# Update stage of a graph network: the vector terms in two buffers, rows copied ahead of turns, contractions issued two at a time into the column halves of TensorE

## The chip, the cores and the metric

One Trainium2 chip, one of its cores. The metric is the device time of one execution of the whole program, in microseconds (us), median of three executions. Lower is better.

## What is computed

Two layers of a graph network over 6,250 nodes and 106,250 edges. Each node has 64 scalars and 32 vectors of 3 components. The change lies wholly in the node update at the end of the second layer. There `xs`, `xv` are a node's aggregated-input features after layer norm and ReLU, and `a0`, `a1` are the sums of the messages of its edges (scalars and vectors):

```python
u0 = jnp.einsum('nu,nv,uvw->nw', xs, a0, Wu_ss) * INV64 + jnp.einsum('nui,nvi,uvw->nw', xv, a1, Wu_vv) * (INV_SQRT3 * INV32)
u1 = jnp.einsum('nu,nvi,uvw->nwi', xs, a1, Wu_sv) * INV_SQRT2048 + jnp.einsum('nui,nv,uvw->nwi', xv, a0, Wu_vs) * INV_SQRT2048
...
return node_features + upd
```

Everything else (norms, the edge network, gathers and scatters of the edges, both segment sums) is the same in both kernels.

## The kernel before, in words

`build` runs three things in order. `prepare_stage` makes tables. `fused_pass` handles all edges of both layers in a hardware loop and leaves three tables of message sums. Then `update_stage` (from L1266) computes the formulas above. It starts at about 2,890 us of the trace, after all edges are done, and shares nothing in time with the edge stage.

`update_stage` takes the 6,250 nodes in 50 **blocks** of 125 nodes, and the blocks in 13 **chunks** of 4 (`NB`; the last chunk has 2 blocks). Each chunk has 24 **steps** (`OPS`), so each block has 6 (`PERIOD`). Each engine runs its own list, written out as a loop over chunks `c` and steps `h`; semaphores tie the lists together. `at` is the step within the block, 0 to 5. What one step holds:

- **TensorE** (PE): `copy_rows` (L1486) spreads node vectors `parts` over 128 partitions into the PSUM tile `rep`. `contract` (L1495) multiplies the product tile `prod` by a slice of `w_vv` and adds it into the PSUM tile `total`: 24 of them make the `Wu_vv` term of a chunk, 500 nodes wide, 64 outputs. Even chunks use partitions 0 to 63 of `total`, odd chunks 64 to 127 (`totals`). Then one fill: `scalar_matrix` (L1507, four a block, at 0, 2, 3 and 5) or `vector_matrix` (L1521, two a block, at 1 and 4). Each fill is two fp32 matmuls that take 64 partitions each, the two row halves of the array. Four steps of each chunk (12, 15, 18, 21) also have `turn_sums` (L1462), which transposes the next chunk's sums, and step 9 has `turn_total` (L1473), which transposes the finished total of the chunk before. Both write the same PSUM tile as `vector_matrix` (`M_AT` of `ym`), so they wait until VectorE has read it.
- **VectorE** (DVE): `product` (L1601) multiplies `rep` by `a_v` into `prod`, a ring of 3. `vector_terms` (L1570, six a block) multiplies the `vector_matrix` result into `terms`. Two each (k = 0 and 1) are made for each component i. `reduce` (L1581, three a block) and `reduce_scalars` (L1589) finish the sums. Once a chunk `close_scalars` and `close_all` (L1608 to L1621) write the result.
- **GpSimd** (POOL): `halve` adds the k = 0 and k = 1 terms of a component (L1365 to `half` or `whole`) and, for the first two components, halves again into `quarter` (L1372). `halve_scalars` (L1378) does the same for `y_terms`. `add_tables` (L1355) adds the three message tables of a coming chunk.
- **ScalarE** (ACT): `scale` (L1429) drains each `scalar_matrix` result in 16 small operations, into `y_terms`. `turned_sums` and `total_rows` (L1411, L1418) copy the transposes and the total out of PSUM, `widen` (L1396, L1399) repeats sums.

The tile `terms` has one copy. So VectorE may write component i of block n with k = 0 only when GpSimd has added up component i of block n-1 (the wait on `halved`). GpSimd in turn starts block n when its first k = 1 term is there (the wait on `terms`, `6 * n + 3 + i + 1`).

```python
if k == 0 and n > 0:
    dve.wait_ge(q["halved"], 3 * n + i - 2)
...
copy_rows(OPS * c + h + 1)
contract(OPS * c + h)
```

`rep` has one copy as well: a row copy waits for the product before it, and a product for its row copy.

Of the kernel before, what the change touches and what calls it, by code (L numbers as in the profile page):

```python
# [9 lines left out]
ALU = mybir.AluOpType  # L10
# [4 lines left out]
TE, TB = 128, 125  # L15
# [1247 lines left out]
def update_stage(nc, a, d, sb_in, ps_in, sems, u, ident, N):  # L1263


    q = sems("upd_", "loaded0 loaded1 sums0 sums1 chain a_wide turned a_t m y drained rep prod done "  # L1266
                     "total_t total terms halved quartered reduced y_halved y_reduced summed out stored0 stored1")
    NB, OPS = 4, 24
    NC = NB * TB
    BLOCKS, CHUNKS = N // TB, -(-N // NC)  # L1270
    PERIOD = OPS // NB
    YV, PAIRS, QUARTERED = 8, 4, 2


    FILLS = (("y", 0), ("m", 0), ("y", 1), ("y", 2), ("m", 1), ("y", 3))
# [2 lines left out]
    with ExitStack() as ctx:  # L1278
# [3 lines left out]
        a_v = sb_in(ctx, "a_v", [128, 2, 3, NC])  # L1282
        sums = sb_in(ctx, "sums_in", [TB, 2, TABLES, NB, C])
        a_wide = sb_in(ctx, "a_wide", [TB, NB, 2 * S + 12 * V])
        prod = sb_in(ctx, "prod", [128, 3, NC])
        terms = sb_in(ctx, "terms", [TB, 3, V, 2, V])
        half, whole = sb_in(ctx, "half", [TB, V, V]), sb_in(ctx, "whole", [TB, V, V])
        quarter = sb_in(ctx, "quarter", [TB, QUARTERED, V, V // 2])
        y_terms, y_half = sb_in(ctx, "y_terms", [TB, 2, S, S]), sb_in(ctx, "y_half", [TB, S, S // 2])
# [23 lines left out]
        def all_loaded(engine, c):  # L1313
            if c > 0:
                engine.wait_ge(loaded[c % 2], CHUNK_LOADS * ((c - 1) // 2 + 1))

        def totals(c):

            return slice(S * (c % 2), S * (c % 2) + S)

        with nc.Block() as block:  # L1321
            @block.sync
# [25 lines left out]
            @block.gpsimd  # L1348
            def _(pool):
                def add_tables(c):  # L1350
                    par, n = c % 2, blocks(c)
                    pool.wait_ge(sums_in[par], 32 * TABLES * (c // 2 + 1))
                    for k in range(1, TABLES):
                        pool.wait_ge(q["chain"], (TABLES - 1) * c + k - 1)
                        pool.tensor_tensor(sums[:, par, 0, 0:n, :], sums[:, par, 0, 0:n, :], sums[:, par, k, 0:n, :],  # L1355
                                           ALU.add).then_inc(q["chain"], 1)

                def halve(n, i):
                    k = 3 * n + i
                    to = half if i < QUARTERED else whole  # L1360
                    pool.wait_ge(q["terms"], 6 * n + 3 + i + 1)
                    pool.wait_ge(q["quartered"], QUARTERED * n + min(i, QUARTERED))
                    if n > 0 and i >= QUARTERED:
                        pool.wait_ge(q["reduced"], k - 2)
                    pool.tensor_tensor(to[:, :, :], terms[:, i, :, 0, :], terms[:, i, :, 1, :], ALU.add) \  # L1365
                        .then_inc(q["halved"], 1)
                    pool.wait_ge(q["halved"], k + 1)
                    if i >= QUARTERED:
                        return
                    if n > 0:  # L1370
                        pool.wait_ge(q["reduced"], k - 2)
                    pool.tensor_tensor(quarter[:, i, :, :], half[:, :, 0:V // 2], half[:, :, V // 2:V], ALU.add) \  # L1372
                        .then_inc(q["quartered"], 1)

                def halve_scalars(n):
                    pool.wait_ge(q["drained"], PAIRS * (n + 1))
                    pool.wait_ge(q["y_reduced"], n)
                    pool.tensor_tensor(y_half[:, :, :], y_terms[:, n % 2, :, 0:S // 2], y_terms[:, n % 2, :, S // 2:S],  # L1378
                                       ALU.add).then_inc(q["y_halved"], 1)

                for n in range(BLOCKS):
                    if n % NB == 0 and 0 < n // NB < CHUNKS - 1:
                        add_tables(n // NB + 1)
                    for i in range(3):
                        halve(n, i)
                    if n == 0 and CHUNKS > 1:
                        add_tables(1)
                    halve_scalars(n)

            @block.scalar  # L1390
            def _(act):
# [22 lines left out]
                def total_rows(c):  # L1414
                    act.wait_ge(q["done"], OPS * (c + 1))
                    act.wait_ge(q["total"], c)
                    n = TB * blocks(c)
                    act.activation(total_t[totals(c), 0:n], total[totals(c), 0:n], ACT.Copy).then_inc(q["total_t"], 1)  # L1418

                def scale(n, pair):  # L1420

# [14 lines left out]
                for c in range(CHUNKS):  # L1436
                    following = c + 1 < CHUNKS
                    for h in range(OPS):
                        b, at = divmod(h, PERIOD)
                        if following and h in TURNS:  # L1440
                            turned_sums(c + 1, TURNS[h])
                        if b < blocks(c) and FILLS[at][0] == "y":
                            scale(NB * c + b, FILLS[at][1])
                        if h == 0 and c > 0:
                            total_rows(c - 1)
                        if h == WIDEN_AT and following:
                            widen(c + 1)
# [3 lines left out]
            def _(pe):  # L1451
# [14 lines left out]
                def turn_total(c, fills, turns):  # L1466

                    pe.wait_ge(q["total_t"], c + 1)
                    pe.wait_ge(q["terms"], 3 * fills)
                    pe.wait_ge(q["a_t"], turns)  # L1470
                    at = totals(c)
                    for b in range(blocks(c)):
                        mm = pe.transpose(turned[0:TB, S * b:S * b + S], total_t[at, TB * b:TB * b + TB], ident[at, at])  # L1473
                    mm.then_inc(q["total"], 1)

                def copy_rows(g):
# [9 lines left out]
                    pe.matmul(rep[:, 0:n], sel_v[:, k, :], parts[:, c % 2, i, 0:n], start=True, stop=True) \  # L1486
                        .then_inc(q["rep"], 1)

                def contract(g):
                    c, h = divmod(g, OPS)  # L1490
                    n = TB * blocks(c)
                    if h == 0 and c >= 2:
                        pe.wait_ge(q["total_t"], c - 1)
                    pe.wait_ge(q["prod"], g + 1)
                    pe.matmul(total[totals(c), 0:n], w_vv[:, h % 8, :], prod[:, g % 3, 0:n], start=(h == 0),  # L1495
                              stop=(h == OPS - 1)).then_inc(q["done"], 1)

                def scalar_matrix(n, pair):

# [25 lines left out]
                for r in range(4):  # L1525
                    turn_sums(0, r, 0)
                copy_rows(0)
                fills, turns, closed = 0, 4, 0
                for c in range(CHUNKS):
                    for h in range(OPS):  # L1530
                        b, at = divmod(h, PERIOD)
                        copy_rows(OPS * c + h + 1)
                        contract(OPS * c + h)
                        if b < blocks(c):
                            kind, k = FILLS[at]
                            if kind == "y":
                                scalar_matrix(NB * c + b, k)
                            else:
                                vector_matrix(NB * c + b, k, turns, closed)
                                fills += 1  # L1540
                        if c > 0 and h == TOTAL_AT:
                            turn_total(c - 1, fills, turns)
                            closed += 1
                        if c + 1 < CHUNKS and h in TURNS:
                            turn_sums(c + 1, TURNS[h], fills)
                            turns += 1
                turn_total(CHUNKS - 1, fills, turns)

            @block.vector
            def _(dve):  # L1550
# [7 lines left out]
                def vector_terms(n, piece):  # L1558

                    c, b = divmod(n, NB)  # L1560
                    k, i = divmod(piece, 3)
                    if i == 0:
                        dve.wait_ge(q["m"], 2 * n + k + 1)
                    if k == 0 and n > 0:
                        dve.wait_ge(q["halved"], 3 * n + i - 2)
                    if k == 0 and i == 0:
                        all_loaded(dve, c)
                        dve.wait_ge(q["chain"], (TABLES - 1) * (c + 1))
                    source_i = (sums[:, c % 2, 0] if k == 0 else h_node[:, c % 2])[:, b, S + V * i:S + V * i + V]
                    dve.tensor_tensor(terms[:, i, :, k, :],  # L1570
                                      ym[0:TB, M_AT, :, :].rearrange("p h (w v) -> p (h w) v", v=V),
                                      spread(source_i, 1, V), ALU.mult).then_inc(q["terms"], 1)

# [18 lines left out]
                def product(g):  # L1592
# [3 lines left out]
                    n = TB * blocks(c)  # L1596
                    dve.wait_ge(q["a_t"], 4 * c + 2 + h // 8)
                    dve.wait_ge(q["rep"], g + 1)
                    if g >= 3:
                        dve.wait_ge(q["done"], g - 2)  # L1600
                    dve.tensor_tensor(prod[:, g % 3, 0:n], rep[:, 0:n], a_v[:, c % 2, h // 8, 0:n], ALU.mult) \  # L1601
                        .then_inc(q["prod"], 1)

                def close_scalars(c):
# [18 lines left out]

                add_first_tables()
                product(0)
                for c in range(CHUNKS):
                    for h in range(OPS):
                        product(OPS * c + h + 1)
# [95 lines left out]
```

## Time and profile before

| what | value |
|---|---|
| time, median of 3 runs | 3810.89 us (3799.52 to 3815.01) |
| the profiled execution, its own time | 3799.3 us |
| its span, first to last instruction | 3797.2 us |
| mean granted TensorE clock over the span | 0.804 of 2.4 GHz |
| busy share of the span: PE, DVE, ACT, POOL | 87%, 63%, 48%, 78% |
| PE LDWEIGHTS | 58% |
| longest groups of the update stage: L1495 PE, L1365 POOL, L1378 POOL | 335.1, 235.6, 226.1 us |
| DVE terms L1570 with `sums_in` (k = 0), idle before them | 46.7 us, most of it for POOL `whole` |

Times are from the start of the span. A row of the timeline gives the start, the duration, the engine, the line, the operation with its tiles, how many instructions were merged (x), and in brackets how long the engine sat idle before it and what released it. "issue" there stands for time in which no releaser was found in the profile, although the program may have had a wait. Records of one engine overlap a little, so the time that an instruction really takes from its engine is read from start to start. A fp32 matmul has two records, so a `scalar_matrix` or `vector_matrix` shows x4. A row of the windows view has the stretch, its length, the busy time and count of PE, PE weight loads, DVE, ACT and POOL, then the mean granted TensorE clock (1.00 is 2.4 GHz, 0.50 is 1.2 GHz), the DMA share and GB/s.

### The profile page before, as it was taken

How to read it: one execution, taken by the hardware profiler on the slowest of the kernel's cores; microseconds unless marked ns; L12 is line 12 of the kernel's file. 1: busy time of each engine (PE TensorE's matmuls, PEld its weight loads, DVE VectorE, ACT ScalarE, POOL GpSimd, SP SyncE). 2: the span in 40 equal slices, each digit the busy share in tenths (PEclk: the TensorE clock that was granted, in tenths of full speed). 3: DMA queues.
4: the chain of work that ended last, by engine and by line, in shares of the span. 5: the costliest groups of instructions: out<-in, count | busy, mean ns of one | idle time of the engine just before them, and what ended most of it. 6: DMA issues, size and time to landing. Idle time of an engine off the chain costs nothing. (4 is left out here: it accounts for less than half of the span.)

```text
span 3797.2 us, 72440 instructions
## 1 busy us (share of the span) xinstructions
PE 3285.3 (87%) x17542; PEld 2217.1 (58%) x17542; DVE 2408.0 (63%) x5803; ACT 1836.1 (48%) x6535; POOL 2964.1 (78%) x2003
## 2 busy tenths in 40 slices
PE   6888888888988998988989887989885898888987
PEld 4567777777767777776767776777662222222222
DVE  5466655565555555555555555565643888888888
ACT  4244433334333333434434343344334888888886
POOL 1458888888888888888888888888875888888887
PEclk9998777677787667777777777676856999999998
DMA  9446656566665655665566566665663111111110
GB/s 258 127 107 120 117 113 116 105 115 116 115 110 114 116 105 113 114 117 112 112 110 116 109 114 110 112 112 107 121 111 64 27 37 43 27 37 43 30 28 15
DMA packets 409888, 369.76 MB, mean 97 GB/s; under 512 B 72902, under 2 KB 364517, under 8 KB 409236
## 3 DMA queue, kind: packets, MB, share of 16 engines
q0 software_dynamic: 159552, 136.26, 25.7%
q1 hardware_dynamic: 246388, 216.53, 22.1%
q10 hardware_dynamic: 3552, 12.34, 0.9%
q8 instruction: 169, 2.77, 0.3%
q14 instruction: 227, 1.86, 0.2%
HBM read 238.50 MB, written 126.42 MB: 96 GB/s over the span
## 5 line engine op out<-in xcount | busy, mean ns | idle before, releaser
L768 POOL DMA_INDIRECT sums<-msg_late,idx_now x831 | 1355.8, 1631 | 269.6 <-issue 218.3
L756 POOL DMA_INDIRECT gathered<-table,src_i x831 | 848.2, 1021 | 357.3 <-issue 273.7
L1137 PEld LDWEIGHTS acc<-hot,msg 128*96 128x96 f32 (+1 forms) x6680 | 888.1, 211 | 180.6 <-issue 144.5
L1137 PE MATMUL acc<-hot,msg 128*96 128x64 f32 (+1 forms) x6680 | 933.0, 296 | 0.0
L1025 ACT ACTIVATE msg_late<-msg_ps 128x160 f32<-128x160 f32 x831 | 248.9, 300 | 1293.9 <-PE msg_ps L1163 1213.6
L1429 ACT ACTIVATE y_terms<-ym,sums_in 125x64 f32<-125x64 f32 x3200 | 680.2, 464 | 129.0 <-PE ym L1507 128.3
L822 DVE TENSOR_TENSOR msg<-w_ps,gathered 128x256 f32<-128x256 f32 x418 | 176.9, 423 | 836.3 <-DMA gathered<-table,src_i 525.4
L1163 PE MATMUL msg_ps<-window,turned_sb 80*128 80x160 f32 x1662 | 522.9, 405 | 71.9 <-ACT turned_sb L1031 48.6
L1156 PE MATMUL turned_ps<-same,hot_late 128*80 128x128 f32 x1662 | 402.7, 332 | 0.0
L1163 PEld LDWEIGHTS msg_ps<-window,turned_sb 80*128 80x128 f32 x1662 | 335.5, 247 | 100.3 <-ACT turned_sb L1031 72.6
L1113 PE MATMUL w_ps<-fc,hid 64*128 64x224 f32 x1672 | 345.1, 497 | 48.8 <-DVE msg L826 46.4
L1365 POOL TENSOR_TENSOR half<-terms 125x1024 f32<-125x1024 f32 x100 | 235.6, 2356 | 140.5 <-DVE terms L1570 133.3
L826 DVE TENSOR_TENSOR msg<-w_ps,gathered 128x288 f32<-128x288 f32 x836 | 339.0, 447 | 0.0
L1495 PE MATMUL total<-prod,w_vv 128*64 128x500 f32 (+1 forms) x624 | 335.1, 620 | 0.0
L1156 PEld LDWEIGHTS turned_ps<-same,hot_late 128*80 128x80 f32 x1662 | 315.3, 194 | 3.4
L1113 PEld LDWEIGHTS w_ps<-fc,hid 64*128 64x128 f32 x1672 | 159.3, 232 | 183.2 <-issue 175.3
L1601 DVE TENSOR_TENSOR prod<-rep,a_v 128x500 f32<-128x500 f32 (+1 forms) x312 | 203.3, 652 | 74.2 <-issue 56.6
L1031 ACT ACTIVATE turned_sb<-turned_ps 80x128 f32<-80x128 f32 x831 | 224.9, 271 | 34.2
L1378 POOL TENSOR_TENSOR y_half<-y_terms 125x2048 f32<-125x2048 f32 x50 | 226.1, 4521 | 3.8
L1507 PE MATMUL ym<-w_ss,hs_t_in 64*125 64x512 f32 x800 | 226.7, 644 | 0.7 <-ACT y_terms L1429 0.7
L1570 DVE TENSOR_TENSOR terms<-ym,sums_in 125x1024 f32<-125x1024 f32 x150 | 179.3, 1217 | 46.7 <-POOL whole L1365 38.7
L1016 ACT ACTIVATE sum_v<-acc 64x192 f32<-64x192 f32 x167 | 53.8, 322 | 303.5 <-PE acc L1137 302.9
(199 smaller groups left out, 4639.9 us busy)
## 6 DMA issues: line engine op xcount, KB each, us to landing
src_rows<-in_src SPq DMA_DIRECT2D x167, 320.0 KB
window<-maps SPq DMA_DIRECT2D x831, 50.0 KB
maps<-maps SPq DMA_DIRECT2D x50, 390.6 KB
es<-in_edge_t SPq DMA_DIRECT2D x84, 192.0 KB
gathered<-table,src_i POOLq DMA_INDIRECT x831
sums<-msg_late,idx_now POOLq DMA_INDIRECT x831
sums<-zeros ACTq DMA_DIRECT2D x24, 500.0 KB, 4.8
es<-in_edge_t SPq DMA_DIRECT2D x84, 128.0 KB
```

Of the source, the lines that this page charges most:

```text
L756: pool.indirect_dma_start(gathered[:, n % BT, :], None, d["table0"][:, :], bass.IndirectOffsetOnAxis(ap=e["src_i"][:, n:n + 1], axis=0)) \
L768: pool.indirect_dma_start(d["sums1"][t % TABLES][:, :], bass.IndirectOffsetOnAxis(ap=e["idx_now"][:, g % 3, k:k + 1], axis=0), msg_late[:, ...
L826: dve.tensor_tensor(msg[:, to + t, 2 * S:MSG].rearrange("p (i w c) -> p i w c", i=3, w=3), spread(w[0:TE, t, 2 * S:W5].rearrange("p (w c) ...
L1025: act.activation(msg_late[:, t % BT, :], msg_ps[0:TE, 0:C], ACT.Copy).then_inc(s["msg_out"], 1)
L1113: mm = pe.matmul(w[0:TE, t, 0:W5], hid[S * t:S * t + S, TE * p:TE * p + TE], b["fc2"][S * t:S * t + S, t, :], start=True, stop=True)
L1137: mm = pe.matmul(acc[0:m, c, :, ds(off, WIN)], msg[:, n % MSGS, col:col + m], hot[:, g % 2, k, 1:5, :], start=False, stop=(k == G - 1), sk ...
L1156: pe.matmul(turned_ps[0:rows, 0:TE], hot_late[:, g % 2, k, :, :].rearrange("p n k -> p (n k)"), same[:, g % 2, k, :], start=True, stop=Tru ...
L1163: pe.matmul(msg_ps[0:TE, 0:C], turned[:, t % 2, :], window[:, t % BT, :], start=True, stop=True) \
L1365: pool.tensor_tensor(to[:, :, :], terms[:, i, :, 0, :], terms[:, i, :, 1, :], ALU.add) \
L1429: last = act.activation(y_terms[:, n % 2, :, v], ym[0:TB, Y_AT[pair], k, S * j:S * j + S], ACT.Copy, scale=sums[:, c % 2, 0, b, v:v + 1])
L1495: pe.matmul(total[totals(c), 0:n], w_vv[:, h % 8, :], prod[:, g % 3, 0:n], start=(h == 0), stop=(h == OPS - 1)).then_inc(q["done"], 1)
L1507: mm = pe.matmul(ym[0:TB, Y_AT[pair], k, :], hs_t[S * k:S * k + S, c % 2, nodes], w_ss[S * k:S * k + S, YV * pair:YV * pair + YV, :].rearr ...
```

## The change

Three parts, all in `update_stage`.

1. `terms` gets a second copy, chosen by `n % 2`. VectorE's k = 0 terms of block n now wait for GpSimd's sums of block n-2, not n-1.
2. In the steps in which a turn follows (9, 12, 15, 18, 21) TensorE issues the row copy of the next step before the turn, not after it.
3. `contract` becomes `contract_two`: every odd step issues two contractions, of products two and three steps old, one into partitions 0 to 63 of `total` and one into 64 to 127. The ring `prod` grows from 3 to 6. `total_rows` copies all 128 partitions, one step later, and `turn_total` is an ordinary matmul against `stack` (two identities one above the other, built once by one VectorE add), which adds the two halves while it transposes. `total` is no longer alternated between chunks, so the first contraction of a chunk waits for the copy of the chunk before.

```diff
-        prod = sb_in(ctx, "prod", [128, 3, NC])
-        terms = sb_in(ctx, "terms", [TB, 3, V, 2, V])
+        prod = sb_in(ctx, "prod", [128, PRODS, NC])
+        stack = sb_in(ctx, "stack", [128, S])
+        terms = sb_in(ctx, "terms", [TB, 2, 3, V, 2, V])
...
-                        if h == 0 and c > 0:
+                        if h == BEHIND - 1 and c > 0:
                             total_rows(c - 1)
...
                     for b in range(blocks(c)):
-                        mm = pe.transpose(turned[0:TB, S * b:S * b + S], total_t[at, TB * b:TB * b + TB], ident[at, at])
+                        mm = pe.matmul(turned[0:TB, S * b:S * b + S], total_t[:, TB * b:TB * b + TB], stack[:, :],
+                                       start=True, stop=True)
...
-                def contract(g):
+                def contract_two(g):
                     c, h = divmod(g, OPS)
                     n = TB * blocks(c)
-                    if h == 0 and c >= 2:
-                        pe.wait_ge(q["total_t"], c - 1)
-                    pe.wait_ge(q["prod"], g + 1)
-                    pe.matmul(total[totals(c), 0:n], w_vv[:, h % 8, :], prod[:, g % 3, 0:n], start=(h == 0),
-                              stop=(h == OPS - 1)).then_inc(q["done"], 1)
+                    if h == 0 and c > 0:
+                        pe.wait_ge(q["total_t"], c)
+                    pe.wait_ge(q["prod"], g + 2)
+                    for k in range(2):
+                        mm = pe.matmul(total[S * k:S * k + S, 0:n], w_vv[:, (h + k) % 8, :], prod[:, (g + k) % PRODS, 0:n],
+                                       start=(h == 0), stop=(h + 2 == OPS))
+                    mm.then_inc(q["done"], 2)
...
-                        copy_rows(OPS * c + h + 1)
-                        contract(OPS * c + h)
+                        if not rows_ahead:
+                            copy_rows(OPS * c + h + 1)
+                        if h % 2 and OPS * c + h > BEHIND:
+                            contract_two(OPS * c + h - 1 - BEHIND)
...
+                        rows_ahead = (c > 0 and h == TOTAL_AT) or (c + 1 < CHUNKS and h in TURNS)
+                        if rows_ahead:
+                            copy_rows(OPS * c + h + 2)
                         if c > 0 and h == TOTAL_AT:
                             turn_total(c - 1, fills, turns)
...
-                    if k == 0 and n > 0:
-                        dve.wait_ge(q["halved"], 3 * n + i - 2)
+                    if k == 0 and n > 1:
+                        dve.wait_ge(q["halved"], 3 * (n - 1) + i - 2)
...
-                    if g >= 3:
-                        dve.wait_ge(q["done"], g - 2)
+                    if g >= PRODS:
+                        dve.wait_ge(q["done"], g - PRODS + 1)
```

TensorE's list in steps 12 to 15 of a chunk in the middle of the stage, before (`rep` is a row copy, `total` a contraction, `ym` from `a_wide` a turn, `ym` from `w_sv` or `w_vs` a vector matrix, `ym` from `w_ss` a scalar matrix):

```order
L1507 MATMUL ym<-w_ss,hs_t_in 125x512 x2
L1462 MATMUL ym<-ident,a_wide 128x125 x4
L1486 MATMUL rep<-parts_in,sel_v 128x500
L1495 MATMUL total<-prod,w_vv 64x500
L1521 MATMUL ym<-w_sv,hs_t_in 125x512 x2
L1486 MATMUL rep<-parts_in,sel_v 128x500
L1495 MATMUL total<-prod,w_vv 64x500
L1507 MATMUL ym<-w_ss,hs_t_in 125x512 x2
L1486 MATMUL rep<-parts_in,sel_v 128x500
L1495 MATMUL total<-prod,w_vv 64x500
L1507 MATMUL ym<-w_ss,hs_t_in 125x512 x2
L1462 MATMUL ym<-ident,a_wide 128x125 x4
```

And the same steps after the change:

```order
L1508 MATMUL ym<-w_ss,hs_t_in 125x512 x2
L1485 MATMUL rep<-parts_in,sel_v 128x500
L1460 MATMUL ym<-ident,a_wide 128x125 x4
L1495 MATMUL total<-prod,w_vv 64x500 x2
L1522 MATMUL ym<-w_sv,hs_t_in 125x512 x2
L1485 MATMUL rep<-parts_in,sel_v 128x500
L1508 MATMUL ym<-w_ss,hs_t_in 125x512 x2
L1485 MATMUL rep<-parts_in,sel_v 128x500
L1495 MATMUL total<-prod,w_vv 64x500 x2
L1508 MATMUL ym<-w_ss,hs_t_in 125x512 x2
L1485 MATMUL rep<-parts_in,sel_v 128x500
L1460 MATMUL ym<-ident,a_wide 128x125 x4
```

The row copy now stands ahead of each turn, and the contractions stand in pairs in every second step. The lists of the other three engines keep their order, but for the one added VectorE operation at the start and ScalarE's copy of the total one step later.

## Rows read from the trace of the kernel before

**Rows 1.** Windows view: the edge stage and the update stage.
```profile
150.00:2887.00 2737.00, 2393.10 (x14746) 1928.02 (x14745) 1567.13 (x4682) 1043.48 (x3038) 2185.88 (x1644) 0.75 0.60 112
...
2919.00:3787.00 868.00, 764.78 (x2319) 206.88 (x2317) 759.24 (x834) 718.72 (x3270) 742.38 (x324) 0.95 0.12 31
```

**Rows 2.** Timeline of ACT: copies of the total of chunks 1 and 10.
```profile
3048.58 0.58 ACT L1418 ACTIVATE total_t<-total 64x500 f32<-64x500 f32 x1
...
3678.38 0.69 ACT L1418 ACTIVATE total_t<-total 64x500 f32<-64x500 f32 x1
```

**Rows 3.** Timeline of POOL over one block, 3304.7 to 3321.3 us.
```profile
3304.70 2.35 POOL L1365 TENSOR_TENSOR half<-terms 125x1024 f32<-125x1024 f32 x1 [1.90 <-DVE terms L1570]
...
3312.40 2.36 POOL L1365 TENSOR_TENSOR whole<-terms 125x1024 f32<-125x1024 f32 x1
3314.84 4.53 POOL L1378 TENSOR_TENSOR y_half<-y_terms 125x2048 f32<-125x2048 f32 x1
3321.27 2.36 POOL L1365 TENSOR_TENSOR half<-terms 125x1024 f32<-125x1024 f32 x1 [1.90 <-DVE terms L1570]
```

**Rows 4.** Timeline of VectorE, POOL and PE, once a chunk: the long stall.
```profile
3346.76 2.32 POOL L1365 TENSOR_TENSOR whole<-terms 125x1024 f32<-125x1024 f32 x1
3349.12 1.23 DVE L1570 TENSOR_TENSOR terms<-ym,sums_in 125x1024 f32<-125x1024 f32 x1 [2.01 <-POOL whole L1365]
...
3350.44 1.06 PE L1473 MATMUL ym<-ident,total_t 64*125 64x64 f32 x4 [4.33 <-issue]
...
3351.44 0.60 PE L1486 MATMUL rep<-parts_in,sel_v 96*128 96x500 bf16 x1
...
3351.97 1.93 PE L1495 MATMUL total<-prod,w_vv 128*64 128x500 f32 x2
...
3353.83 2.07 PE L1521 MATMUL ym<-w_vs,a_s 64*125 64x512 f32 x4
```

**Rows 5.** Waits of VectorE in the update stage: total us, times, longest.
```profile
DVE prod L1601 <- issue: 56.6, 77, 2.0
DVE terms L1570 <- POOL whole L1365: 38.7, 29, 2.1
DVE terms L1570 <- POOL half L1365: 7.4, 10, 0.8
```

**Rows 6.** Timeline of VectorE: a product late behind a turn of TensorE.
```profile
3308.48 0.68 DVE L1601 TENSOR_TENSOR prod<-rep,a_v 128x500 f32<-128x500 f32 x1 [1.01 <-issue]
```

**Rows 7.** Timeline of PE: one step at the full clock.
```profile
2909.54 0.39 PE L1486 MATMUL rep<-parts_in,sel_v 96*128 96x500 bf16 x1
...
2909.85 1.05 PE L1495 MATMUL total<-prod,w_vv 128*64 128x500 f32 x2
...
2910.84 1.13 PE L1507 MATMUL ym<-w_ss,hs_t_in 64*125 64x512 f32 x4
...
2911.90 0.39 PE L1486 MATMUL rep<-parts_in,sel_v 96*128 96x500 bf16 x1
```

**Rows 8.** Timeline of VectorE: work back to back.
```profile
3335.99 2.34 DVE L1570 TENSOR_TENSOR terms<-ym,h_node 125x1024 f32<-125x1024 f32 x2
3338.26 0.67 DVE L1601 TENSOR_TENSOR prod<-rep,a_v 128x500 f32<-128x500 f32 x1
3338.84 1.21 DVE L1570 TENSOR_TENSOR terms<-ym,h_node 125x1024 f32<-125x1024 f32 x1
3339.97 0.67 DVE L1601 TENSOR_TENSOR prod<-rep,a_v 128x500 f32<-128x500 f32 x1
3340.56 2.27 DVE L1589 TENSOR_REDUCE y_sum<-y_half 125x64 f32<-125x2048 f32 x1
```

**Rows 9.** Windows view: the granted clock after the stall, and in the last chunk.
```profile
3350.00:3355.00 5.00, 4.56 (x11) 1.80 (x11) 3.80 (x7) 2.63 (x8) 3.67 (x1) 0.54 0.01 2
...
3760.00:3765.00 5.00, 3.52 (x13) 0.99 (x13) 4.27 (x6) 5.00 (x28) 4.71 (x4) 1.00 0.00 0
3765.00:3770.00 5.00, 4.05 (x13) 1.46 (x13) 4.57 (x8) 4.04 (x20) 4.07 (x1) 0.68 0.01 3
```

More of the change, by code:

```diff
@@ L1266, in update_stage @@
     q = sems("upd_", "loaded0 loaded1 sums0 sums1 chain a_wide turned a_t m y drained rep prod done "
-                     "total_t total terms halved quartered reduced y_halved y_reduced summed out stored0 stored1")
+                     "stacked total_t total terms halved quartered reduced y_halved y_reduced summed out stored0 stored1")
     NB, OPS = 4, 24
@@ L1272, in update_stage @@
     YV, PAIRS, QUARTERED = 8, 4, 2
+    PRODS, BEHIND = 6, 2
     FILLS = (("y", 0), ("m", 0), ("y", 1), ("y", 2), ("m", 1), ("y", 3))
@@ L1315, in all_loaded @@
                 engine.wait_ge(loaded[c % 2], CHUNK_LOADS * ((c - 1) // 2 + 1))
-        def totals(c):
-            return slice(S * (c % 2), S * (c % 2) + S)
         with nc.Block() as block:
@@ L1364, in halve @@
                         pool.wait_ge(q["reduced"], k - 2)
-                    pool.tensor_tensor(to[:, :, :], terms[:, i, :, 0, :], terms[:, i, :, 1, :], ALU.add) \
+                    pool.tensor_tensor(to[:, :, :], terms[:, n % 2, i, :, 0, :], terms[:, n % 2, i, :, 1, :], ALU.add) \
                         .then_inc(q["halved"], 1)
@@ L1417, in total_rows @@
                     n = TB * blocks(c)
-                    act.activation(total_t[totals(c), 0:n], total[totals(c), 0:n], ACT.Copy).then_inc(q["total_t"], 1)
+                    act.activation(total_t[:, 0:n], total[:, 0:n], ACT.Copy).then_inc(q["total_t"], 1)
                 def scale(n, pair):
@@ L1468, in turn_total @@
                     pe.wait_ge(q["total_t"], c + 1)
+                    pe.wait_ge(q["stacked"], 1)
                     pe.wait_ge(q["terms"], 3 * fills)
                     pe.wait_ge(q["a_t"], turns)
-                    at = totals(c)
                     for b in range(blocks(c)):
-                        mm = pe.transpose(turned[0:TB, S * b:S * b + S], total_t[at, TB * b:TB * b + TB], ident[at, at])
+                        mm = pe.matmul(turned[0:TB, S * b:S * b + S], total_t[:, TB * b:TB * b + TB], stack[:, :],
+                                       start=True, stop=True)
                     mm.then_inc(q["total"], 1)
@@ L1527, in _ @@
                 copy_rows(0)
-                fills, turns, closed = 0, 4, 0
+                fills, turns, closed, rows_ahead = 0, 4, 0, False
                 for c in range(CHUNKS):
@@ L1546, in _ @@
                             turns += 1
+                contract_two(OPS * CHUNKS - BEHIND)
                 turn_total(CHUNKS - 1, fills, turns)
@@ L1569, in vector_terms @@
                     source_i = (sums[:, c % 2, 0] if k == 0 else h_node[:, c % 2])[:, b, S + V * i:S + V * i + V]
-                    dve.tensor_tensor(terms[:, i, :, k, :],
+                    dve.tensor_tensor(terms[:, n % 2, i, :, k, :],
                                       ym[0:TB, M_AT, :, :].rearrange("p h (w v) -> p (h w) v", v=V),
@@ L1598, in product @@
                     dve.wait_ge(q["rep"], g + 1)
-                    if g >= 3:
-                        dve.wait_ge(q["done"], g - 2)
-                    dve.tensor_tensor(prod[:, g % 3, 0:n], rep[:, 0:n], a_v[:, c % 2, h // 8, 0:n], ALU.mult) \
+                    if g >= PRODS:
+                        dve.wait_ge(q["done"], g - PRODS + 1)
+                    dve.tensor_tensor(prod[:, g % PRODS, 0:n], rep[:, 0:n], a_v[:, c % 2, h // 8, 0:n], ALU.mult) \
                         .then_inc(q["prod"], 1)
@@ L1625, in _ @@
                 product(0)
+                dve.tensor_tensor(stack[:, :], ident[:, 0:S], ident[:, S:2 * S], ALU.add).then_inc(q["stacked"], 1)
                 for c in range(CHUNKS):
```

## The prediction

> **What bounds the kernel now.** I began with the windows view by stage [rows 1]. The edge stage runs to about 2887 us and the change touches nothing in it, so 76% of the time stands. The update stage is the rest. In its 868 us no engine is full: PE 764.8 us busy (88%), DVE 759.2 (87%), ACT 718.7 (83%), POOL 742.4 (86%). Four engines at much the same load and none of them full means a ring of waits, so the next view was the timeline, to find the ring and its period. The copies of the total mark the chunks: from chunk 1 to chunk 10 they are 629.8 us apart, 9 chunks, so **70.0 us a chunk** [rows 2].
>
> The POOL timeline shows the ring inside a block [rows 3]. The first `half` of a block starts at 3304.70, the next block's at 3321.27: 16.57 us. Five operations on `terms` take 10.1 us (3304.70 to 3314.84), `y_half` 4.5, and 1.90 us are spent waiting for VectorE's terms. What these terms wait for is POOL's own `whole` of the block before, because `terms` has one copy: `whole` ends, VectorE writes the last k = 0 term, TensorE may then overwrite its bank (turn, vector matrix), VectorE writes the k = 1 terms, POOL starts again. This is a closed loop through three engines, and `y_half` lies beside it.
>
> Once a chunk POOL also adds tables (two operations, about 3.2 us), and the loop shows it in full [rows 4]: `whole` starts only at 3346.76, the term waits 2.01 us and starts at 3349.12, and `turn_total`, which stands in PE's list behind the wait for that term, starts at 3350.44 after 4.33 us of idle PE. The turn is followed by low-clock work: a contraction lasts 1.93 us in place of 1.05 [rows 4, 7], and the window's granted clock is 0.54, so most of it at 1.2 GHz [rows 9]. Of VectorE's idle time, 38.7 + 7.4 us are for POOL at `terms` and 56.6 us are in front of products [rows 5]; the products' share is PE being late with the row copy, as behind a turn, 1.01 us [rows 6].
>
> **The change, part by part.** Its size is worked out against the profiled execution (span 3797.2 us, 3799.3 with what lies around it). That one is 11.6 us under the median of the runs, 3810.89, so I subtract the same saving from the median.
>
> *Second copy of `terms`.* The k = 0 terms then wait for sums that are a whole block older. The loop is cut, and the 46.1 us at VectorE, the 1.90 us at POOL and the 4.33 us stall at PE lose their cause. Nothing is added.
>
> *What is late next* is then plain load. POOL, from start to start, needs 16.57 - 1.90 = 14.67 us a block, so 4 x 14.67 + 3.2 = **61.9 us a chunk** [rows 3]. VectorE: 759.24 us busy in 868, so 0.875 x 70.0 = **61.2 us a chunk** [rows 1]. ACT: 718.72 in 868, so 58.0 us. Sum over the stage for POOL: 50 x 14.67 = 733.5, plus 12 pairs of table additions x 3.2 = 38.4, together 772 us, against 868 us now. So POOL's floor allows **96 us** and no more.
>
> *Contractions in pairs.* At full clock a PE step is: row copy 0.31 us, contraction 0.99, fill 1.06, together 2.36 [rows 7]. 24 steps are 56.6 us, with turns (about 0.5 each, five of them) 59 us: nearly as much as POOL. No row shows two column halves at work together. The nearest one shows two row halves: the fill is two matmuls of 512 columns, four records, and takes 1.06 us, hardly more than the one contraction of 500 columns, 0.99. So the bounds for a pair are 0.99 us (wholly together) and 1.98 (one behind the other); below 0.99 nothing is to be had, since each half streams all its columns. I take 1.0, because the row of the fill is the same engine doing the same kind of split. PE's chunk is then 24 x 0.31 + 12 x 1.0 + 24 x 1.06 + 5 x 0.5 = 47.4 us, and PE has room under 61.9. The Trainium skill ("TensorE: Matmul & The Clock Gate", section on the measured speedup against the span model) speaks a little against this: three column tiles gave 2.38 times, not 3. By that rate a pair would cost an estimated 1.25 us; only the step with the shortest VectorE work would feel it, an estimated 13 us less saved over 50 blocks. The row of the fill shows no such loss for row halves.
>
> *Does PE then keep up within a step?* `rep` has one copy, so PE and VectorE meet at each product, and a long PE step counts even where PE's mean is low. VectorE's steps, start to start: product 0.58, term pair 2.27, single term 1.13, `y_sum` about 2.2 [rows 8]; the three reductions of a block are about 2.5 by what is left of 61.2 / 4. So steps at 0 to 5 are 1.7, 2.8, 2.9, 2.3, 2.3, 2.9 us. PE's odd steps, with the pair, are 0.31 + 1.0 + 1.06 = 2.37 and its even ones 1.37. Only at 3 is PE level with VectorE, so PE hides.
>
> *Row copies ahead of turns.* A turn (0.5 us) and the row copy used to stand in front of the next product, 1.01 us at the worst [rows 6]. Now only the turn follows, beside VectorE's term or product. Of the 56.6 us most goes; it is part of the 96, not added to it. If PE did not keep up, this cover would be gone.
>
> *Small things.* The total's copy is one step later and the first pair of a chunk waits for it, at step 3, while ACT copies after its first drain of the chunk: no wait that I can find, at most the copy, 0.6 us a chunk. It stays in one operation with 128 partitions. `turn_total` as a matmul streams the same 64 columns: nothing. The ring of 6 gives VectorE two steps of slack on `done`. One VectorE add at the start: under 1 us. Start of the stage: PE's first steps run at the low clock, and the first contraction (1.9 us there) leaves VectorE's way; I count 4 us saved.
>
> *Sum.* Two nearly equal loads do not both run without gaps. POOL's table additions, 3.2 us, fall in one block, and VectorE's closing in another. POOL may lag VectorE by some 1.5 us without harm: a block of POOL is 14.67 us, while the way back from `whole` (a reduction, a product, the term, then the five operations) is 13.1. So I leave 0.9 us a chunk. A further 1.2 us a chunk is for falls of the clock (below). 12.5 chunks x 2.1 = 26 us. Saved: 96 - 26 + 4 = **74 us**, 64 us a chunk. 3810.9 - 74 = **3737 us**.
>
> **The rivals.**
>
> *A. The clock falls more often.* PE would be at work 47.4 of 64 us, 74%. The clock stood at 1.00 in 3760 to 3765 with 3.52 of 5 us busy and was 0.68 in the next window [rows 9]; the edge stage has 0.75 on average at 87% busy [rows 1]. In favour: this load is near those. Against: today's falls follow gaps of several us, and the new gaps are about 1 us each. At the low clock a step costs 0.53 for the copy, 1.86 for a pair, 2.0 for the fill [rows 4], so an odd and an even one 4.4 + 2.5 = 6.9 us, where VectorE has about 5.0: 1.9 us lost for each fall of some 7 us. Two falls in each chunk more: 25 x 1.9 = 48 us, time **3785**. The Trainium skill ("TensorE: Matmul & The Clock Gate", section on loop structure) warns of waits between bursts of matmuls that take the clock down; the 4.33 us stall followed by 0.54 agrees, gaps of 1 us are not shown.
>
> *B. The halves do not run together.* A pair costs 1.98 us and PE's odd steps 3.35, so VectorE waits 0.5 at 1 and 5 and 1.0 at 3, about 2.1 us a block: 105 us over 50 blocks against 100 us to be had. A chunk then takes 61.2 + 4 x 2.1 = 69.6 us, as now; with a little from the start and the turns: **3800**, no change. This is the case in which the change does not do what it says. For it: no row shows column halves. Against: the row halves' 1.06 us.
>
> *C. Slower: a fall of the clock in every block.* The mechanism is A's, with its place in steps at 3 and 5 of each block. 50 x 1.9 = 95 us lost beside 74 saved: **3832**. It decides from 39 falls in the stage on. Against it: at the low clock PE is busy without a gap, and the window after the stall is back at full speed within some 7 us.
>
> **How the numbers follow.** My forecast has 0.63, A 0.20, B 0.12, C 0.05. Low end: POOL at its floor and nothing left idle, 96 + 4 = 100 us saved, 3711. High end: it takes in most of A, 3785. Left out are B, C and the upper part of A, about 0.2. About 0.5% (19 us) is what a measurement of this kernel can tell from no change. Faster by more: the forecast and all of A, 0.83; within: B, 0.12; slower: C, 0.05.
>
> **What would show it.** In the changed profile the copies of the total should be 63 to 65 us apart; the wait of `terms` for POOL and the 4.3 us in front of `turn_total` gone; POOL and VectorE over 94% busy in the stage; PE's row copies waiting for products (its slack) and hardly any product waiting for a row copy; the contraction rows as x4 with about 1.0 us from start to start, row copy after pair and fill at 2.4. Wrong would be: a pair near 2 us (B), windows at 0.5 scattered over the stage (A, C), or a saving that shows in the stage and not in the time.

## The result, and the profile after

The changed kernel takes **3787.19 us** (median of 16 runs, 3775.31 to 3799.53), the kernel before 3808.72 us (16 runs, 3794.62 to 3817.46) in the same comparison. The ratio is **0.9948, 95% interval 0.9935 to 0.9960**: about 20 us saved, where 74 were forecast. The time lies outside the stated range by 2 us, on the slow side.

The windows view of the changed kernel, for the edge stage and for 600 us in the middle of the update stage (rows 1 are the counterpart; the columns are the same). The last line is the kernel before over the same 600 us:

```profile
150.00:2887.00 2737.00, 2329.74 (x14563) 1906.86 (x14727) 1565.34 (x4679) 1041.18 (x3038) 2187.45 (x1640) 0.76 0.57 112
3100.00:3700.00 600.00, 481.54 (x1668) 136.30 (x1666) 560.06 (x586) 505.10 (x2316) 518.20 (x227) 0.90 0.14 36
...
3100.00:3700.00 600.00, 531.23 (x1613) 142.90 (x1613) 530.09 (x575) 505.63 (x2301) 513.95 (x226) 0.96 0.13 34
```

The edge stage takes as long as before: the first copy of the total starts at 2979.57, before at 2978.99. In the update stage PE is down from 89% to 80% busy, as meant. VectorE is up from 88% to 93%; time in which an operation is held up counts as busy here. POOL stands at 86% as before, and the granted clock fell from 0.96 to 0.90. The copies of the total, which mark the chunks (rows 2):

```profile
3045.05 0.84 ACT L1416 ACTIVATE total_t<-total 128x500 f32<-128x500 f32 x1
...
3115.78 0.84 ACT L1416 ACTIVATE total_t<-total 128x500 f32<-128x500 f32 x1
...
3668.73 0.84 ACT L1416 ACTIVATE total_t<-total 128x500 f32<-128x500 f32 x1
```

From the first to the last there are 9 chunks: **69.3 us a chunk**, not 64 (70.0 before). These 9 chunks save only 6 us; the stretch from copy 0 to copy 1 saves 4.1 and the one from copy 10 to copy 12 saves 4.4. So a chunk time speaks for the middle of the stage, the ratio for the whole time. The groups view tells where VectorE's time went:

```profile
L1624 DVE TENSOR_TENSOR result<-kept_in,vec 125x384 f32<-125x384 f32 (+1 forms) x13 | 45.7, 3516 | 0.0
L1577 DVE TENSOR_TENSOR terms<-ym,sums_in 125x1024 f32<-125x1024 f32 x150 | 177.8, 1213 | 0.0
L1608 DVE TENSOR_TENSOR prod<-rep,a_v 128x500 f32<-128x500 f32 (+1 forms) x312 | 202.6, 649 | 59.7 <-issue 47.4 <-PE rep L1485 11.5
```

The terms no longer wait for POOL at all (46.1 us in rows 5). But the first closing add of a chunk, one operation of 384 elements, has a mean of 3516 ns. Before, the same group read:

```profile
L1617 DVE TENSOR_TENSOR result<-kept_in,vec 125x384 f32<-125x384 f32 (+1 forms) x13 | 8.4, 646 | 0.0
```

And the products still wait 47.4 us, nearly as long as in rows 5. The timeline of the changed kernel around one closing add shows both costs (start, duration, engine, line, what; idle time before in brackets):

```profile
3342.96 1.22 DVE L1588 TENSOR_REDUCE vec<-whole 125x32 f32<-125x1024 f32 x1 [0.61 <-POOL whole L1363]
...
3343.01 4.49 POOL L1376 TENSOR_TENSOR y_half<-y_terms 125x2048 f32<-125x2048 f32 x1
...
3344.10 3.94 DVE L1624 TENSOR_TENSOR result<-kept_in,vec 125x384 f32<-125x384 f32 x1
...
3348.97 0.39 PE L1485 MATMUL rep<-parts_in,sel_v 96*128 96x500 bf16 x1 [3.58 <-DVE prod L1608]
...
3351.82 0.60 PE L1485 MATMUL rep<-parts_in,sel_v 96*128 96x500 bf16 x1 [1.40 <-DVE prod L1608]
...
3353.99 1.94 PE L1495 MATMUL total<-prod,w_vv 128*64 128x500 f32 x4
...
3355.86 1.82 PE L1522 MATMUL ym<-w_sv,hs_t_in 64*125 64x512 f32 x4
...
3358.08 0.68 DVE L1608 TENSOR_TENSOR prod<-rep,a_v 128x500 f32<-128x500 f32 x1 [2.42 <-issue]
```

POOL's `y_half` runs from 3343.01 to 3347.50. VectorE's add starts inside it and ends at 3348.04, half a us after it: it does its 0.6 us of work once POOL is done. PE has 3.58 us without work. Its first row copy after that still runs at the full clock (0.39 us). After a further gap of 1.40 us the next one takes 0.60, so the clock has fallen. The pair then takes 1.94 us and the vector matrix behind it 1.82, and VectorE waits 2.42 us for the row copy behind these two.

Before, the same add ran in a pause of POOL. That pause was made by the loop that the change cuts: POOL waited 4.75 us for terms while the stalled VectorE closed the chunk.

```profile
3354.78 0.67 DVE L1617 TENSOR_TENSOR result<-kept_in,vec 125x384 f32<-125x384 f32 x1
...
3358.42 2.36 POOL L1365 TENSOR_TENSOR half<-terms 125x1024 f32<-125x1024 f32 x1 [4.75 <-DVE terms L1570]
```

Two causes were thus in question: the **port** (my name for this: a VectorE operation with two SBUF operands is held up while POOL works) and the **clock** (a less busy PE loses its clock more often). All chunk times below are from the copies of the total, over chunks 1 to 10 of the profiled execution; "low windows" are those with a granted clock under 0.9 among the 120 windows of 5 us from 3050 to 3650 us. The kernel before has 17 of them, the changed kernel 35. Each chunk time is from one execution.

### The profile page after: what moved, and what is told of

Same layout as the page of the kernel before. It is cut to its first block and busy times, and to the rows that moved or that the text cites. A ratio compares the mean times of both kernels' runs of the same rounds, so it can differ in the third digit from the quotient of the medians.

```text
span 3783.6 us, 72388 instructions
## 1 busy us (share of the span) xinstructions
PE 3128.9 (83%) x17425; PEld 2181.8 (58%) x17592; DVE 2437.1 (64%) x5804; ACT 1827.3 (48%) x6535; POOL 2971.5 (79%) x2003
## 5 line engine op out<-in xcount | busy, mean ns | idle before, releaser
L1113 PE MATMUL w_ps<-fc,hid 64*128 64x224 f32 x1672 | 346.2, 498 | 64.1 <-DVE msg L826 63.5
L1608 DVE TENSOR_TENSOR prod<-rep,a_v 128x500 f32<-128x500 f32 (+1 forms) x312 | 202.6, 649 | 59.7 <-issue 47.4
L1508 PE MATMUL ym<-w_ss,hs_t_in 64*125 64x512 f32 x800 | 235.9, 668 | 4.0 <-ACT y_terms L1427 3.9
L1485 PEld LDWEIGHTS rep<-parts_in,sel_v 96*128 96x128 bf16 x312 | 30.3, 97 | 354.7 <-DVE prod L1608 259.7
L1104 PE MATMUL hid_ps<-es,fc 128*128 128x384 f32 (+1 forms) x336 | 172.8, 608 | 38.0 <-issue 26.9
```

The costliest lines, as they stand in the source:

```text
L1113: mm = pe.matmul(w[0:TE, t, 0:W5], hid[S * t:S * t + S, TE * p:TE * p + TE], b["fc2"][S * t:S * t + S, t, :], start=True, stop=True)
L1508: mm = pe.matmul(ym[0:TB, Y_AT[pair], k, :], hs_t[S * k:S * k + S, c % 2, nodes], w_ss[S * k:S * k + S, YV * pair:YV * pair + YV, :].rearr ...
```

## The experiments

### Each part alone

The second copy of `terms` alone (part 1 of the diff):

> The kernel before with the second copy of terms alone. Theory 1 (port): with the loop cut, VectorE's closing add of two SBUF operands no longer falls into a pause of POOL but into y_half, lasts about 3.9 us in place of 0.65, and eats 3.3 us of each chunk; with the turns still ahead of row copies VectorE then needs 61.2 + 3.3 + 4.5 = 69 us a chunk: ratio to before 0.99 to 1.00. Theory 2 (only the clock is to blame in the changed kernel): PE works as much as before, the clock stays at 1.00, the closing add costs nothing that matters, a chunk takes 65 to 66 us: ratio 0.985 to 0.988.

Measured: ratio 0.9936 (0.9912 to 0.9959), 68.1 us a chunk, 14 low windows. The closing add takes 3562 ns here too, with single contractions and the clock at 0.96: it comes with the cut loop, not with the clock. Theory 2's time was not reached, and theory 1 was 1 us a chunk too dark. This part alone is about as good as the whole change.

Row copies ahead of turns alone (part 2):

> The kernel before with the row copies ahead of turns alone. Both theories: the loop through terms stays, the row copy is taken out of the stretch between turn and vector matrix (0.3 us in five steps of a chunk), so 0 to 15 us less: ratio 0.996 to 1.00.

Measured: 0.9975 (0.9957 to 0.9993), 68.9 us a chunk, as expected. VectorE's waits at products fall from 56.6 to 28.6 us, and those at `terms` for POOL rise from 46.1 to 61.1: part of the time only moved to the next wait. The closing add stays at 671 ns.

Contractions in pairs alone (part 3):

> The kernel before with the contractions in pairs (ring of 6, total in halves, stack) alone. The loop through terms stays but in even steps has no contraction in front of the vector matrix, 1 us a block less. Theory 1: the stall once a chunk stays and with it the pause in which the closing add runs, 0.65 us each; a chunk takes 67 us, ratio 0.990. Theory 2 (clock): PE's load falls to 70%, windows below 0.9 appear outside the stall, a chunk stays at 69 to 70 us, ratio 0.997 to 1.005.

Measured: **1.0064 (1.0034 to 1.0093), slower**, 72.1 us a chunk, 38 low windows. The closing add takes 649 ns, so the port has no part in it. The windows view of this kernel:

```profile
3100.00:3700.00 600.00, 459.83 (x1607) 132.37 (x1605) 512.31 (x557) 483.16 (x2222) 495.32 (x217) 0.89 0.13 34
```

PE is 77% busy, and VectorE's waits at products have grown from 56.6 to 84.7 us. Theory 1 expected a gain of 3 us a chunk here and fell. Theory 2 was right in its direction, and too mild. The timelines from 3050 to 3650 us show where VectorE's added waits stand. Waits at products during PE work at 1.2 GHz, or at most 0.5 us behind it, are 15 us in the kernel before and 32 us here; all others are 24 and 23 us. The same count gives 32 and 4 us for the changed kernel.

Parts 1 and 2 without part 3, that is, the changed kernel with single contractions:

> Second copy of terms and row copies ahead, contractions one by one as before: the changed kernel without its third part. PE has 59 us of work in a chunk. Theory 1 (port): VectorE 61.2 + 3.3 = 64.5 and two loads near it, 66 us a chunk with the clock near 1.00, closing adds at 3.9 us. Theory 2 (clock): the falls of the clock, which are gone here, are all the loss: 63 to 64 us a chunk, ratio 0.98, so clearly faster than the changed kernel. Rival 3: PE at 59 us is the bound in odd steps and a chunk takes 69 us or more.

Measured: **0.9897 (0.9870 to 0.9925)**, 66.9 us a chunk, 14 low windows. Faster than the changed kernel: part 3 as a whole (the pairs, the later copy, the turn by matmul) costs 2.4 us a chunk, or 19 us of the whole time by the ratios. VectorE's waits at products beside low-clock work are 7 us here in the same 600 us, against 32. It is not the 63 to 64 us of theory 2, and the closing add takes 3629 ns; the run `tr_close` below clears it. Rival 3 falls: 59 us of PE work fit.

### The port

Both closing adds on POOL instead of VectorE, in the changed kernel:

```diff
+                def close_all(c):
+                    par, n = c % 2, blocks(c)
+                    all_loaded(pool, c)
...
+                    pool.tensor_tensor(by_component(result[:, par, 0:n, S:C]),
...
                 for n in range(BLOCKS):
+                    if n % NB == 1 and n > NB:
+                        close_all(n // NB - 1)
```

> The changed kernel with both closing adds (result from kept and vec, result from kept and y_sum) moved from VectorE to POOL, in front of the halving of the next block. Theory 1 (port): no VectorE operation with two SBUF operands is left; VectorE loses 3.9 + 0.4 us a chunk, POOL gains about 1.7; the 3.6 us wait of PE behind it and the fall of the clock after it go: 65 to 66 us a chunk, ratio to before 0.980 to 0.986. Theory 2 (clock alone): the falls go on, 68 to 69 us a chunk, ratio 0.992 to 0.995, as the changed kernel.

Measured: **0.9831 (0.9813 to 0.9849)**, 64.5 us a chunk: 4.8 us a chunk less than the changed kernel. The saving against before goes from 20 to some 64 us, so 44 of the 54 us that were missing come back. POOL takes 974 and 714 ns for the two adds. VectorE also sheds the adds' own work, 1.06 us a chunk, so not all of the 4.8 is the port. With what follows from it the port was still the larger part of what was missing. 28 low windows remain.

The adds left on VectorE, but at step 13 in place of 10:

```diff
-                        if h == CLOSE_AT and c > 0:
+                        if h == 13 and c > 0:
                             close_all(c - 1)
```

> The changed kernel with the two closing adds still on VectorE but three steps later (step 13 in place of 10), where POOL is in its short operations and not at the start of y_half. Theory 1 (port): the first add lasts what is left of POOL's running operation, 1 to 2.5 us in place of 3.9, and a chunk is 1.5 to 2.5 us shorter than the changed kernel's 69.3: ratio 0.988 to 0.992. Theory 2: same as the changed kernel, 0.995.

Measured: 0.9901 (0.9879 to 0.9923), 67.0 us a chunk. The first add now takes a median of 1886 ns, between 0.7 and 2.8 us in the 12 full chunks, according to where POOL stands. One chunk of this kernel:

```profile
3414.26 2.34 POOL L1363 TENSOR_TENSOR half<-terms 125x1024 f32<-125x1024 f32 x1
3414.34 2.80 DVE L1624 TENSOR_TENSOR result<-kept_in,vec 125x384 f32<-125x384 f32 x1
3416.68 1.54 POOL L1370 TENSOR_TENSOR quarter<-half 125x512 f32<-125x512 f32 x1
3417.02 1.48 DVE L1628 TENSOR_TENSOR result<-kept_in,y_sum 125x256 f32<-125x256 f32 x1
```

The first add ends 0.54 us after POOL's `half` (3417.14 against 3416.60), as long as it needs by itself from start to start. POOL's `quarter`, met by the first add, takes 1.54 us in place of 1.28, so the loser can be either engine. The second add then waits for `quarter`. The same operations at another step are worth 2.3 us a chunk, with no work taken from VectorE.

The adds on POOL in the kernel before, nothing else changed:

> The kernel before with the closing adds on POOL alone. There the vector add ran in a pause of POOL and took 0.65 us, so nothing is held up by the port: if the port cost comes only with the cut loop, POOL's added 1.7 us a chunk fall into its pause and the ratio is 0.998 to 1.005. If moving the adds has a value of its own on VectorE (1.2 us a chunk less): 0.995 to 0.998.

Measured: 1.0005 (0.9985 to 1.0025), 69.9 us a chunk. With the loop in place there is nothing to gain: the conflict belongs to the changed order, not to the adds.

### The clock

A matmul of zero weights (adds nothing to the total) in the even steps 2 and 4 of a block, to keep PE busy:

```diff
+                        if at in (2, 4) and h > 2:
...
+                            pe.matmul(total[0:S, 0:TB * blocks(c)], nought[:, :], prod[:, (OPS * c + h - 3) % PRODS, 0:TB * blocks(c)],
+                                      start=False, stop=False)
```

> The changed kernel with an added matmul that adds nothing (weights of zero, 500 columns, fp32, into the open total) in the two even steps of a block in which PE has room, so PE's load rises by 8 us a chunk. Theory 2 (clock): the clock stays near 1.00 and products no longer wait behind slow steps, 2 to 4 us less a chunk: ratio 0.983 to 0.990. Theory 1 (port alone): clock up, time the same or 0.5 us a chunk longer.

Measured: 0.9975 (0.9957 to 0.9993), 69.9 us a chunk, clock 0.94, 24 low windows. Worse than without, as theory 1 had it. And with the adds on POOL too:

> Both remedies together, closing adds on POOL and the matmuls of zero weights. If the two causes add up, the 64 us a chunk of the prediction is reached: ratio 0.978 to 0.982. If one cause is the whole, it is no better than the better one of the two alone.

Measured: 0.9853 (0.9833 to 0.9874), 65.2 us a chunk, against 64.5 without fillers. The clock stood at 0.98 with 7 low windows, so it was held, and yet nothing came of it: the two remedies do not add up. Two fillers put 2 us of work in front of other work in each block, and VectorE's idle time in front of products rose from 45.8 to 60.9 us. One filler, at step 2 only, where VectorE has most to do:

> The changed kernel with closing adds on POOL and the matmul of zero weights in one step of a block only (at 2, where VectorE has 2.9 us of work), in place of two. In the run with two the clock was 0.98 but a chunk took 65.2 us. If the second filler (at 4) was what stood in the way: 63.5 to 64.2 us a chunk, clock about 0.95, ratio 0.979 to 0.982. If fillers in general delay the work behind them as much as the clock gives back: 64.5 to 65.2 us, ratio 0.983 to 0.986.

Measured: **0.9791 (0.9768 to 0.9815)**, 63.5 us a chunk, clock 0.97, 12 low windows. The idle time in front of products is 35.4 us. So the second filler was in the way. That the first one gains is likely but rests on little: 1 us a chunk, in one execution of each, and two ratios whose intervals just touch (0.9813 to 0.9849 without it), each taken against the kernel before but on two different chips.

The plain way to the same end is to leave the contractions single. The changed kernel without part 3 and with the adds on POOL:

> Second copy of terms, row copies ahead, closing adds on POOL, contractions one by one: the changed kernel with its third part taken out and the port cleared. In the pair without the port cleared, single contractions were faster (66.9 against 69.3 us a chunk). Theory 1 (the pairs cost by the clock, whatever else): PE busy near 95%, clock at 0.96 or more, a chunk takes 63.0 to 64.0 us, ratio to before 0.975 to 0.982, and at most 15 windows of 5 us below 0.9 between 3050 and 3650 us. Theory 2 (the falls of the clock in the changed kernel come from the wait behind the closing add, and pairs are worth their place once it is gone): PE at 59 us a chunk is late in steps at 0, and a chunk takes 65 to 66 us, ratio 0.984 to 0.987, slower than the pairs' 0.983.

Measured: **0.9811 (0.9785 to 0.9837)**, 63.3 us a chunk, no low window at all. The windows view:

```profile
3100.00:3700.00 600.00, 566.83 (x1787) 153.33 (x1786) 570.53 (x622) 558.45 (x2541) 579.58 (x265) 1.00 0.14 36
```

POOL is 97% busy and VectorE 95%. By my sum POOL is the bound: 61.9 + 1.7 for the two adds is 63.6 us, an estimate 0.3 above what was measured. In chunk time it is 1.2 us better than the pairs with the port cleared; the ratios' intervals overlap (0.9785 to 0.9837 and 0.9813 to 0.9849), so in the whole time the two aren't told apart with certainty. It and the run before it are the best two kernels of the study, both faster than the kernel before and than the changed one, and not told apart from each other.

Last, the same without the row copies ahead:

> Second copy of terms and closing adds on POOL; row copies behind the turns and contractions one by one, as before. Against the same with row copies ahead (tr_close) it gives the price of the turns: VectorE's waits of 1.0 us behind two turns, 0.4 behind two and about 1 behind the total, 2 to 4 us a chunk, so 66 to 67 us a chunk, ratio 0.984 to 0.989. Rival: PE's waits take them up and the two are equal within 0.5 us a chunk.

Measured: 0.9850 (0.9828 to 0.9871), 64.8 us a chunk. The row copies ahead are worth 1.5 us a chunk once the rest is cleared, less than the 2 to 4 expected.

### That a fall needs no long gap

In the changed kernel each closing add leaves PE idle for 3.6 us, so its falls do not speak for pairs alone. The kernel with pairs and the adds on POOL has no such gap. It does have one wait of 1.23 us before a pair, for the copy of the total, which ends at 3092.67, some 19 us before this fall. Its windows over the fall:

```profile
3100.00:3105.00 5.00, 4.05 (x16) 0.98 (x14) 5.00 (x5) 5.00 (x29) 4.84 (x4) 1.00 0.00 2
3105.00:3110.00 5.00, 2.98 (x12) 0.69 (x10) 5.00 (x7) 5.00 (x29) 4.78 (x3) 1.00 0.00 0
3110.00:3115.00 5.00, 4.36 (x15) 1.88 (x17) 3.80 (x7) 4.47 (x17) 4.79 (x3) 0.63 0.00 0
3115.00:3120.00 5.00, 4.86 (x14) 0.98 (x10) 3.75 (x5) 1.79 (x9) 5.00 (x4) 0.69 0.02 6
```

And PE's timeline in it:

```profile
3101.36 0.38 PE L1500 MATMUL rep<-parts_in,sel_v 96*128 96x500 bf16 x1 [0.95 <-DVE prod L1623]
...
3105.85 0.39 PE L1500 MATMUL rep<-parts_in,sel_v 96*128 96x500 bf16 x1 [0.69 <-DVE prod L1623]
...
3108.70 0.39 PE L1500 MATMUL rep<-parts_in,sel_v 96*128 96x500 bf16 x1 [0.42 <-DVE prod L1623]
3110.03 1.06 PE L1486 MATMUL ym<-stack,total_t 128*125 128x64 f32 x8 [0.95 <-DVE terms L1592]
3111.69 2.07 PE L1537 MATMUL ym<-w_vs,a_s 64*125 64x512 f32 x4 [0.60 <-DVE y_sum L1630]
```

After 3092.67 no gap reaches 1 us, several of 0.4 to 0.95 us follow one another, and the vector matrix at 3111.69 already runs at 1.2 GHz (2.07 us against 1.13).

## Why the prediction was wrong

**The loop through `terms`: right.** The waits of `terms` for POOL and the 4.33 us stall are gone; t_only shows a gain from this part alone (0.9936).

**The price of a pair: right.** A pair starts at 3313.03 and the fill after it at 3314.01 in the changed kernel, 0.98 us, where I took 1.0:

```profile
3313.03 1.06 PE L1495 MATMUL total<-prod,w_vv 128*64 128x500 f32 x4
3314.01 1.13 PE L1508 MATMUL ym<-w_ss,hs_t_in 64*125 64x512 f32 x4
```

Rival B is out, and so is the estimated 1.25 us that I drew from the figure for three column tiles in the Trainium skill ("TensorE: Matmul & The Clock Gate", section on the measured speedup against the span model).

**"What is late next is then plain load": the step that failed.** I took VectorE's 61.2 us a chunk from a trace in which the closing add cost 0.65 us and carried it into an order where POOL has no pause. I never asked which of VectorE's operations can run only beside an idle POOL. The add stands right after `reduce` of `whole`, and POOL starts `y_half`, its longest operation, when that reduction starts. In the 12 full chunks the add takes 3.8 to 4.0 us ten times and 3.0 to 3.1 twice, in place of 0.65: in the middle of the stage 3.3 us a chunk more. VectorE's load was thus 560.06 of 600 us, or 64.7 us a chunk in place of 61.2, and alone above the 64 that I forecast. Moving the adds to POOL took off 4.8 of the 5.3 us a chunk that were missing (close_pool); that contains what follows from the held add (PE without work, the low clock) and the adds' own 1.06 us. With single contractions the same step is worth 3.6 us (tr, 66.9, against tr_close, 63.3).

The Trainium skill has the rule that I should have weighed ("SBUF — State Buffer", section on who interferes with whom): a VectorE instruction with two SBUF inputs contends with a GpSimd instruction that reads SBUF, the one that comes second waits for the whole of the first, and a reduction or an operation with one SBUF input does not contend. The trace agrees: `result<-kept_in,vec` took 3.94 us and ended 0.54 us after `y_half`, while the reductions of `whole` and the terms (one operand in PSUM) stayed at 1.22 and 1.21 us beside a busy POOL.

**"A further 1.2 us a chunk is for falls of the clock": too little, and part 3 counted as a gain.** I gave the pairs credit for PE room that nobody needed: by my own sums singles need 59 us a chunk and POOL 61.9. With single contractions a chunk takes 2.4 us less (port not cleared) and 1.2 us less (port cleared). Rival A named this mechanism and my chance for it was too low; its 3785 us is near the measured time, but partly by luck, since it counts two more falls a chunk and no held add. In the middle of the stage the clock fell 17 times in 600 us against 9 before, about one more a chunk and not two. "The new gaps are about 1 us each" was given as a reason against falls and is none.

**Smaller steps.** "At most the copy, 0.6 us a chunk": the first pair of a chunk waited up to 2.2 us for the copy of the total, 11.9 us in 12 times. "Nothing" for `turn_total`: as a matmul against `stack` it has 8 records and 1.06 us, as a transpose it had 4 and 0.62, both at the full clock. "Most of it goes" for products behind turns: parts 1 and 2 together bring the products' waits without a found releaser from 56.6 to 20.7 us (tr), right; with the pairs they are back at 47.4.

What stays open: how much of the cost of part 3 (2.1 us a chunk in p_only) is the clock and how much the later copy and the longer turn. No run took these apart. The count of waits speaks for the clock: the waits beside low-clock work grew from 1.7 to 3.8 us a chunk in p_only, the others stayed at 2.8. None of the growth stands at the products of steps 3 to 5, where the wait for the copy would show directly, and the turn is only 0.44 us longer. That tells where the waits stand; it is no run in which the clock alone was changed, and the wait for the copy may itself have helped the clock to fall.

## What to carry to other kernels

Where a change removes a pause of an engine, list what ran in that pause on the other engines, and price it anew: an add that costs 0.65 us beside an idle POOL costs what is left of POOL's operation beside a busy one. Put adds of two SBUF operands on POOL itself, or beside its short operations. Making TensorE faster where it is not the bound can cost time: here it waited more, its clock fell more often, and the waits behind its slow work were longer. Look first at whether its slower form fits under the real bound.

## What the runs showed of the hardware that I had not expected

- A VectorE add with two SBUF operands (125x384, fp32) took 0.65 us with POOL idle and 3.94 us when it began 1.1 us into a 4.49 us POOL add. It ended 0.54 us after POOL did. It works the other way too: POOL's `quarter` took 1.54 us in place of 1.28.
- The granted clock fell to 1.2 GHz after a stretch with 2.98 us busy of 5 and, for some 18 us, no gap of 1 us; with 94% of PE busy and single contractions it never left 2.4 GHz in the 120 windows from 3050 to 3650 us.
- Two contractions of 128 rows and 64 columns, fp32, into the two column halves take 0.98 us together, where one alone takes 0.99.
- With a matmul that adds nothing in one step of each block, the kernel with pairs (adds on POOL) had 12 low windows in place of 28, and took 63.5 us a chunk in place of 64.5 in the profiled executions, ratio 0.9791 in place of 0.9831; the gain in time is likely, not certain.
